# Eight-layer transformer block on one core: first attention core in groups of four heads, with the softmax sums made apart

## What was changed

In L0's core a group is four heads with strips of 32 output rows, and all 32 rows of a strip are values, so that no column of ones has room beside them. The sums are made apart: GpSimd adds the exponentials of the first three key tiles (`partial_sums`), TensorE multiplies this sum by a column of ones and the last key tile by a two-column mask (`sums`), ScalarE copies it out, and a third set of transposes turns it (`turned(g, 2)`). The addition of the two softmaxes' outputs moves from VectorE to GpSimd (`combine`). The values are read as they were loaded, without a copy into padded tiles. Both cores go by pairs of units, with two score products together; the query tile is laid out by chunk (`[P, 16, S]`), so it is loaded by four DMAs in pieces of 256 bytes; the maxima rows of a group are two DMAs, begun eight units (four steps of two) ahead of their use.

```diff
-                    for buf, src in ((w["KT"][0], "kt_d"), (w["QT"][0], "qt_d")):
-                        sp.dma_start(buf[:], w[src][0:TPB].rearrange("j p (c q) -> p j c q", q=P)).then_inc(first_in, 16)
+                    sp.dma_start(w["KT"][0][:], w["kt_d"][0:TPB].rearrange("j p (c q) -> p j c q", q=P)
+                                 ).then_inc(first_in, 16)
+                    for j in range(TPB):
+                        sp.dma_start(w["QT"][0][:, :, j * P:(j + 1) * P], w["qt_d"][j].rearrange("p (c q) -> p c q", q=P)
+                                     ).then_inc(first_in, 16)
...
-    VC = 1024 // H
-    GH = P // VC
-    NG, NP = H // GH, GH // 2
+    VC, GH, NP = 32, 4, 2
+    NG = H // GH
     MAIN = S if rope else S - 16
     SQK, SM = 64.0, 256.0
     SCALE = float(HD) ** -0.5
     NOUT = 1 if rope else 2
     NR = GH * NOUT
-    PTB = 2 * NP if rope else 3
-    UPG = TPB * NP
-    NMG = GH * TPB
-    TG, TU, TM = B * NG, B * NG * UPG, B * NG * NMG
-    EARLY = 2 if rope else 0
-    AHEAD = 2 * NMG + 2 + 2 * EARLY
+    PTB = 4 if rope else 6
+    UPG, NMG = TPB * NP, GH * TPB
     UB = NG * UPG
+    TG, TU, TM = B * NG, B * UB, B * NG * NMG
+    LEAD = 8
+    AHEAD = NMG + 2 + 2 * LEAD
...
+            V = [w["Vc"][:].rearrange("p j (h d) -> p j h d", d=HD),
+                 sb("Vc1", [P, TPB, D])[:].rearrange("p j (h d) -> p j h d", d=HD)]
+            Vd = [w["Vdc"][:].rearrange("p (h d) -> p h d", d=HD), sb("Vdc1", [P, D])[:].rearrange("p (h d) -> p h d", d=HD)]
+            ones, which = sb("ones", [P, VC]), sb("which", [P, VC])
+            psum3 = sb("psum3", [P, NP, 2, S])
+            tmp = sb("tmp", [P, TPB, GH, HD])
...
+        at_rows = {g * UPG - LEAD: g for g in range(1, TG)}
         ring, use = {}, []
-        at_rows = {rows_unit(g): g for g in range(TG) if rows_unit(g) >= 0}
         for m in range(AHEAD):
             use.append(("max", m))
-            if m % NMG == 3 and m // NMG >= 1 and rows_unit(m // NMG - 1) < 0:
-                use.append(("rows", m // NMG - 1))
-        for n in range(TU):
-            for m in range(AHEAD + 2 * n, min(TM, AHEAD + 2 * n + 2)):
-                use.append(("max", m))
+            if m == NMG + 3:
+                use.append(("rows", 0))
...
-                for i in range(GH):
-                    c, base, _ = chunk(g, i)
-                    for o in range(NOUT):
-                        row = base + 3 * HD + o
-                        sp.dma_start(QT[b % 2][row:row + 1, :, c, :],
-                                     mrow[i * NOUT + o:i * NOUT + o + 1, g % 2, :].rearrange("p (j q) -> p j q", q=P)
-                                     ).then_inc(row_in[g % 2], 16)
+                for i in range(2):
+                    c, base, _ = chunk(g, i if rope else 0)
+                    row = base + 3 * HD + (0 if rope else i)
+                    sp.dma_start(QT[b % 2][row:row + 1, c:c + NR // 2, :],
+                                 mrow[i * NR // 2:(i + 1) * NR // 2, g % 2:g % 2 + 1, :]).then_inc(row_in[g % 2], 16)
...
+            def partial_sums(G, kt):
+                for p in range(NP):
+                    n = G * UPG + kt * NP + p
+                    pool.wait_ge(exp_done, n + 1)
+                    if kt == 1:
+                        if G:
+                            pool.wait_ge(sum_mm, G)
+                        first = PT[:, (n - NP) % PTB]
+                    else:
+                        pool.wait_ge(p_added, G * 2 * NP + p + 1)
+                        first = psum3[:, p]
+                    g.tensor_tensor(psum3[:, p], first, PT[:, n % PTB], ALU.add).then_inc(p_added, 1)
+            def combine(G):
+                pool.wait_ge(b_done, G + 1)
+                c0 = G % NG * GH * HD
+                av = A[:, :, c0:c0 + GH * HD].rearrange("p j (h d) -> p j h d", d=HD)
+                g.tensor_tensor(av, av, tmp[:], ALU.add).then_inc(a_sum, 1)
...
+                for G in range(TG):
+                    b = G // NG
+                    if G % NG == 0 and b and b + 1 < B:
+                        pool.wait_ge(sT_done, b * UB)
+                        pool.wait_ge(pv_done, b * UB)
+                        load(b + 1)
+                        load_values(b + 1)
+                    partial_sums(G, 1)
+                    partial_sums(G, 2)
+                    if G:
+                        combine(G - 1)
+                combine(TG - 1)
...
-                nc.tensor.matmul(psM[:, slot, :], QT[b % 2][base:base + n, j, c, :], KT[b % 2][base:base + n, :, c, :],
+                nc.tensor.matmul(psM[:, slot, :], QT[b % 2][base:base + n, c, j * P:(j + 1) * P], KT[b % 2][base:base + n, :, c, :],
                                  start=True, stop=True).then_inc(s_done, 1)
...
-                        pe.wait_ge(a_done, g * NOUT)
-                    for i in range(2):
-                        last = nc.tensor.matmul(pd[i * VC:(i + 1) * VC, :], Vd[b % 2][:, g % NG * GH + i, :],
-                                                PT[:, n % PTB, i, :], start=True, stop=True)
+                        pe.wait_ge(b_done, g)
+                    for m in range(n + 1 - NP, n + 1):
+                        for i in range(2):
+                            r = 2 * of_unit(m)[2] + i
+                            last = nc.tensor.matmul(px[r * VC:(r + 1) * VC, :], Vd[b % 2][:, g % NG * GH + r, :],
+                                                    PT[:, m % PTB, i, :], start=True, stop=True)
...
+            def sums(g):
+                if g == 0:
+                    pe.wait_ge(const_done, 1)
+                pe.wait_ge(d_ev, g + 1)
+                pe.wait_ge(p_added, (g + 1) * 2 * NP)
+                for r in range(GH):
+                    nc.tensor.matmul(px[r * VC:(r + 1) * VC, :], ones[:], psum3[:, r // 2, r % 2, :], start=True, stop=False)
+                for r in range(GH):
+                    n = g * UPG + (TPB - 1) * NP + r // 2
+                    last = nc.tensor.matmul(px[r * VC:(r + 1) * VC, :], which[:], PT[:, n % PTB, r % 2, :], start=False,
+                                            stop=True)
+                last.then_inc(sum_mm, 1)
...
+            for n in range(0, TU, 2):
+                g, s = n // UPG, n % UPG // 2
+                scores_t(n + 2)
+                scores_t(n + 3)
+                if g and s == 3 and not rope:
+                    turned(g - 1, 1)
+                more(n)
+                values(n + 1)
+                more(n + 1)
+                if n in at_rows:
+                    maxima_rows(at_rows[n])
+                if g and rope and s == 2:
+                    turned(g - 1, 0)
+                if g and not rope:
+                    if s == 0:
+                        sums(g - 1)
+                    elif s < 3:
+                        turned(g - 1, 2 if s == 1 else 0)
...
+            def sums_out(g):
+                act.wait_ge(sum_mm, g + 1)
+                nc.scalar.activation(oT[:, 2, :], px[:], ACT.Copy).then_inc(sum_ev, 1)
...
+            def slot_free(n):
+                g, kt, p = of_unit(n)
+                act.wait_ge(pv_done, n - p + NP)
+                if rope:
+                    return
+                if kt == TPB - 1:
+                    act.wait_ge(sum_mm, g + 1)
+                else:
+                    act.wait_ge(p_added, g * 2 * NP + (kt == 2) * NP + p + 1)
...
+            def inverse(g):
+                dve.wait_ge(ot_T, 3 * g + 1)
+                if g:
+                    dve.wait_ge(b_done, g)
+                v.reciprocal(rec[:], t4[:, :, :, 0:NOUT]).then_inc(inv_done, 1)
```

More of the change, by code:

```diff
@@ L1673, in attention_core_block @@
         sb, ps = tiles_of(nc, ctx, f"ac{env.count}")
[L1674 to L1677, removed]
+        KT, QT = w["KT"] + [sb("KT1", [P, TPB, 16, P], F16)], w["QT"] + [sb("QT1", [P, 16, S], F16)]
+        if rope:
+            Vc = w["Vc"]
+            V = [sb(f"V{i}", [P, TPB, H, VC]) for i in range(2)]
+        else:
[5 more added lines that the diff above has]
+            tmp = sb("tmp", [P, TPB, GH, HD])
         PT = sb("PT", [P, PTB, 2, S])
-        oT = sb("oT", [P, NOUT, S])
-        A, tmp = sb("A", [P, TPB, D]), (None if rope else sb("tmp", [P, TPB, GH, HD]))
+        oT = sb("oT", [P, 1 if rope else 3, S])
+        A = sb("A", [P, TPB, D])
         nmax, mx = sb("nmax", [P, 2, TPB, GH, NOUT]), sb("mx", [P, 2, TPB, NR], F16)
@@ L1694, in attention_core_block @@
         sT_done, exp_done, pv_done = sem("scoresT"), sem("exp"), sem("pv")
[L1695 removed]
+        o_ev, d_ev, sum_mm, sum_ev = sem("group_ev"), sem("dca_ev"), sem("sums"), sem("sums_ev")
+        ot_T, inv_done, a_done, b_done, a_sum = (sem("group_T"), sem("inverse"), sem("attn_norm"), sem("dca_norm"),
+                                                 sem("attn_sum"))
+        p_added = sem("p_added")
+        const_done = sem("core_consts")
         block = ctx.enter_context(nc.Block())
@@ L1706, in of_unit, with maxima_of, loads @@
             return g, u // NP, u % NP
```

(182 more changed lines are left out.)

71 lines of the change are left out of this document (37 added, 34 removed).

## What the kernel has to compute

```python
def _L0_xattn_ref(x, y, ...):           # y: the context, its last 16 rows are y_dca
    q = _ln((x @ Wq + bq).reshape(b, s1, H, HD), qn_w, qn_b)
    ...
    ctx = _attn(qT, k, v)               # softmax over the first 496 keys
    ctx_dca = _attn(qT, k_dca, v_dca)   # a second softmax over the last 16
    return (ctx + DCA_WEIGHT * ctx_dca) @ Wo + bo
def _attn(q, k, v):
    s = jnp.einsum('bhqd,bhkd->bhqk', q, k) * SCALE
    p = jax.nn.softmax(s, axis=-1)
    return jnp.einsum('bhqk,bhkd->bhqd', p, v)
```

## The kernel as it stood

| | before |
|---|---|
| time, median of 3 | 3682.25 us |
| the profiled execution's own time | 3679.52 us |
| its span | 3677.7 us |
| TensorE busy | 2622.3 us (71%) |
| VectorE busy | 2358.2 us (64%) |
| ScalarE busy | 1590.1 us (43%) |
| GpSimd busy | 994.7 us (27%) |
| mean granted TensorE clock | 0.863 |

### Profiler output for the unedited kernel

How to read it: one execution, slowest core, us unless ns; L and a number is a source line. 1 busy time by engine, 2 the same in 40 slices (tenths; PEclk the granted TensorE clock), 3 DMA queues, 4 the chain that set the end, 5 groups by cost and what they waited for, 6 DMA issues and landing times. The chain is left out here.

```text
span 3677.7 us, 45536 instructions
## 1 busy us (share of the span) xinstructions
PE 2622.3 (71%) x13916; PEld 1204.5 (33%) x13916; DVE 2358.2 (64%) x4171; ACT 1590.1 (43%) x2191; POOL 994.7 (27%) x874
## 2 busy tenths in 40 slices
PE   3978998799564375276667479972978888748991
PEld 1532333344231131021112257751522222324760
DVE  6656664555735535698889766656667777455664
ACT  3534543244221134444444245541646666222870
POOL 5760000000000112476667222215640000001434
PEclk9979999799676586598899689995979999859995
DMA  3542101110000000000000167753531100111995
GB/s 130 206 152 75 58 13 58 38 35 23 3 0 9 19 0 0 1 1 0 0 0 0 46 217 238 238 168 106 227 126 70 51 8 13 76 51 61 331 314 162
DMA packets 148632, 305.96 MB, mean 83 GB/s; under 512 B 18323, under 2 KB 65439, under 8 KB 146038
## 3 DMA queue, kind: packets, MB, share of 16 engines
q1 hardware_dynamic: 125542, 223.49, 17.2%
q0 software_dynamic: 22928, 80.49, 6.7%
HBM read 210.34 MB, written 93.32 MB: 83 GB/s over the span
## 5 line engine op out<-in xcount | busy, mean ns | idle before, releaser
L1970 DVE TENSOR_REDUCE ac_nmax<-ac_M 128x1 f32<-128x512 f32 (+1 forms) x768 | 496.4, 680 | 214.8 <-PE ac_M L1822 213.1
L1951 ACT ACTIVATE ac_PT<-ac_S 128x1024 f32<-128x1024 f32 x384 | 386.1, 1017 | 184.8 <-PE ac_S L1851 182.3
L2700 PE MATMUL sc_y<-sc_hc,ident 128*128 128x512 f32 x512 | 294.1, 659 | 140.9 <-POOL sc_hc L2676 140.5
L2676 POOL TENSOR_TENSOR sc_hc<-sc_h,sc_cs 128x512 f32<-128x512 f32 x256 | 324.2, 1267 | 174.1 <-DVE sc_h L2778 170.2
L2778 DVE TENSOR_TENSOR_SCAN sc_h<-sc_dA,sc_dB 128x512 f32<-128x512 f32 x256 | 309.9, 1212 | 9.7 <-ACT sc_dA L2738 9.7
L1867 PE MATMUL ac_o<-ac_PT,ac_V 128*32 128x512 f32 (+1 forms) x1536 | 276.9, 614 | 1.0 <-ACT ac_PT L1951 0.8
L2738 ACT ACTIVATE sc_dA<-sc_dl,sc_A 128x512 f32<-128x512 f32 x256 | 176.4, 690 | 177.3 <-DVE sc_h L2778 177.3
L2700 PEld LDWEIGHTS sc_y<-sc_hc,ident 128*128 128x128 f32 x512 | 79.6, 193 | 333.5 <-POOL sc_hc L2676 330.4
L2770 DVE TENSOR_TENSOR sc_dB<-ss_du,sc_b 128x512 f32<-128x512 f32 x256 | 168.5, 659 | 15.8 <-PE sc_b L2690 15.8
L1822 PE MATMUL ac_M<-KT,QT 64*128 64x512 f16 (+1 forms) x384 | 133.5, 421 | 41.8 <-DVE ac_nmax L1970 28.6
L813 POOL DMA_INDIRECT mo_g<-normalised,mo_cur x112 | 146.3, 1306 | 61.4 <-POOL mo_cur L809 44.3
(11 more groups left out here) (482 smaller groups left out, 5866.1 us busy)
## 6 DMA issues: line engine op xcount, KB each, us to landing
slot_results<-mo_o SPq DMA_DIRECT2D x56, 512.0 KB, 4.0
mo_up<-in_w_gate SPq DMA_DIRECT2D x24, 704.0 KB, 5.5
mo_up<-in_w_up SPq DMA_DIRECT2D x24, 704.0 KB, 6.9
keys_t<-ap_kto SPq DMA_DIRECT2D x32, 512.0 KB, 2.6
queries_t<-ap_qto SPq DMA_DIRECT2D x32, 512.0 KB, 2.7
mo_up<-in_exp_up SPq DMA_DIRECT2D x32, 512.0 KB, 6.4
mo_dn<-in_exp_down SPq DMA_DIRECT2D x32, 512.0 KB, 7.2
mo_dn<-in_w_down SPq DMA_DIRECT2D x24, 512.0 KB, 7.3
```

The source lines that it names most:

```text
L1951: nc.scalar.activation(PT[:, n % PTB, :, :], psS[:, 2 * (n % 2):2 * (n % 2) + 2, :], ACT.Exp, scale=SCALE / (SQK * SQK)).then_inc(exp_done, 1)
L1970: last = v.tensor_reduce(out[:, :, 0], sc[:, 0:MAIN], AX.X, ALU.max)
L2676: nc.gpsimd.tensor_tensor(hc[:, m % RC, :], h[:, m % RH, :], cs[:, n % 2, :], ALU.mult).then_inc(hc_done, 1)
L2700: nc.tensor.matmul(py[:, c, :], env.id32[:], hc[:, m % RC, :], start=(n == 0), stop=(n == NS - 1)).then_inc(y_mm, 1)
```

## On the chip

Faster: a run takes 1.5% less time than it did.

The changed kernel takes 3627.61 us (median of 4 runs, 3624.01 to 3629.14), beside 3681.54 for the kernel before on the same chip: ratio 0.9846, 95% interval 0.9829 to 0.9864, 54 us less.

What follows compares the result with a forecast made beforehand. The two attention cores' savings or losses were taken to go straight into the time, with TensorE setting the first core's pace. Terms -69 + 8 + 5 - 15 = -71 us gave 3611 us, range 3570 to 3650.

Steps and rivals of the forecast that it cites:

- the narrower strips of the value products in L0: First core: a unit's value products fall from 1.08 us to the last core's 0.53, saving 4.4 us per four heads.
- The gain of a group: First core: net 4.3 us saved for four heads, from 22.1 us; 69 us over 16 groups.
- The rest of the change: First core, per four heads: second softmax's products save 1.0 us, output transposes 0.6, maxima rows' set 0.4; new sums add 2.1.
- the 5 that come back at its end: First core's end: some 5 us return of about 13 us spent on 16 more maxima before the first exponential.
- GpSimd's 10 us of additions: First core: four additions per group take 10 us plus 1.3 for the combination, inside 17.8 us.
- The query loads: Query loads in 256-byte pieces, wanted earlier in the batch, may cost 5 us in all.
- The longer start: Before the first exponential: 16 more maxima cost about 13 us, some 5 returning at the core's end.
- a more even spacing of the maxima: Last core: two score products together space maxima pairs evenly, shrinking VectorE's 50 us of waiting in 250; perhaps 15 us saved.

## Afterwards

### Why the prediction was right in its direction and 17 us too far

**The main cause is the narrower strips of the value products in L0.** The forecast said that a unit's four value products (a unit is two heads by 128 keys) cost 0.53 us with strips of 32 rows and 1.08 us with 64. Measured: with the strips alone put back to 64 rows the kernel took 3673.9 us instead of 3627.6, and L0's core 363.6 us, where it takes 314.0 with the change and 367.8 before. So the strips are worth 49.6 us of that core. One record takes 605 to 622 ns by the profile at either width; the difference shows only in the busy time of a group of them, 0.54 us a unit with the change for 1.08 before. The Trainium skill, "TensorEngine Tiling (Array Packing)", Overview, gives a speedup of up to 2 times where a dimension is 64 or less and of up to 4 times where it is 32 or less. The traces come near that factor of two between the widths: 0.96 us a unit with the strips put back, 0.54 with the change, a factor of 1.8.

**The gain of a group was somewhat too large.** It was put at 4.3 us for four heads, 4.4 of them from the strips and nothing net from the rest. By the starts of the exponentials a group went mostly from 21.7 to 17.9 us, 3.8 less, and with the wide strips it took 21.5. So the strips gave 3.6 us. The 1.08 us of the kernel before was a price for four records at a time; the change issues eight at a time, and eight 64-row records took 1.94 us. Sixteen groups at 3.8 are 61 us and not 69. The rest of the change (the second softmax's products, fewer transposes, the order, less the new sums) was not taken apart. With the wait named next taken away, L0's core is 70 us shorter (367.8 to 297.6), where the forecast's terms for it, 69 and the 5 that come back at its end, make 74. So that part was nearly met only because some 9 us came beside the steady groups, mostly at the core's start and end, while each group gave less.

**The first group was the step that was missed.** The forecast set GpSimd's 10 us of additions against a group of 17.8 us and found room. That holds in the steady state (four additions at 2.36 us each, and 84 us of waiting in 240). But it did not follow GpSimd's own order: ahead of the first addition stands the splitting of the output weights, which no other engine waited for before. ScalarE waited 15.8 us, and with the splitting moved to later groups the kernel took 3605.3 us, 23 less, 16.4 of them in L0's core.

**The query loads were undersized.** They were put at 5 us in all. The first maxima of L0 begin 5.3 us later, and the stretch up to L3's first maximum is 8.4 us longer. With the old layout and one transfer for each row the kernel took 3605.6 us, 21 us less; some 3.6 of these are a chance of VectorE's start in L3, told below. The loads with 256-byte pieces run at about 225 GB/s in slices where the 4 KB pieces ran at about 415, with 8,544 packets under 512 bytes for 342, and the stores of values wait behind them: 5.8 us where there was no wait, and 12.0 where there were 6.9. The Trainium skill, "DMA: Bandwidth & Descriptors", Specifications, names 512 bytes as the least size for full rate; by that rule, too, these pieces are too small, and the trace agrees. The forecast looked at the loads inside the core, not at those under the projection.

**The longer start was put too high.** It was put at 13 us with 5 returned. The time from the first maximum to the first exponential grew by 6.3 us in L0 (19.2 to 25.6). Sixteen more maxima at 0.73 us are 11.7 us, but the kernel before also stood 5.1 us there, waiting for the first maxima rows to arrive, and with more maxima to do meanwhile that wait is gone. The forecast had no term for it. In L3 the stretch kept its length (27.1 us): the maxima ahead went from 38 to 34, and the time of four was lost again in one conversion on VectorE.

**In L3 the size was about right, the cause in part.** The forecast was 15 us, from a more even spacing of the maxima; 17.7 were found, and 23 us (20.2 of them in L3) with only the order of two lines changed in the kernel before. VectorE's waiting for scores fell there from 50.3 to 36.6 us in 250, as forecast. But the same order also puts four score products side by side and makes them cheaper (174 of them took 44.3 us, then 192 took 35.0), which the forecast did not have; the two were not separated.

Together, by the profiles: -74 us were forecast for L0's core, and -53.8 came, with the wait in it; -15 for L3, and -17.7 came; +13 for the longer start, and +6.3 came; +5 for the loads, and +13.7 came (5.3 + 8.4). With 0.3 at the end of the span that is -51.2 us, by the medians -54. The total came within 17 us partly by luck: the start, put too high, covered most of what the loads took beyond their term, and what was left is about the wait that was missed.

### What to carry to other kernels

When an output has 64 rows or fewer, look at the busy time of a group of products and not at the mean of one: if strips can be halved, the sums that were held in the spare rows can be made apart and still leave a gain. Work newly given to an idle engine must be placed in that engine's own order, and its first use looked for separately from its mean load. A layout that saves small transfers inside a loop is to be paid where the tile is loaded, and there by whoever stores through the same queue.

### What was not expected of the hardware

TensorE writes the products for the maxima into two PSUM banks in turn, and VectorE reduces them. In L3 this exchange was sensitive to where the pairs of products stand: with the same instructions, moving one pair behind its neighbour took a group from 13.3 to 12.6 us.

A conversion to f16 on VectorE, 0.16 us of work, lasted 4.26 us in the changed kernel and 4.30 in the one with wide strips, at the start of L3. In both it ended 0.04 us behind GpSimd's clearing of a value tile (3.53 us). In four other traces it met the end of the same clearing, took 0.43 to 0.48 us and ended 0.03 to 0.04 us behind it, and in the one where it began first it took 0.16. The traces name no releaser for it, so why the two are tied is not shown; but it moves the time by 3.5 to 4 us from one kernel to the next.

The clock at the start of L0's core was less expected. Busy time of each engine (PE, PEld, DVE, ACT, POOL, then the granted clock), before:

```profile
220.00:229.00 9.00, 2.42 (x19) 1.76 (x18) 1.22 (x1) 1.88 (x1) 0.00 (x0) 0.50 0.29 117
229.00:248.00 19.00, 11.54 (x24) 2.28 (x23) 14.39 (x38) 1.87 (x2) 15.51 (x17) 0.50 0.76 291
```

and after:

```profile
229.00:248.00 19.00, 11.95 (x23) 2.04 (x21) 14.43 (x39) 0.00 (x0) 7.88 (x12) 0.50 0.72 218
248.00:261.00 13.00, 11.12 (x23) 2.26 (x22) 11.13 (x33) 2.78 (x3) 2.58 (x3) 0.50 0.62 180
```

In both kernels the granted clock is 0.50, the 1.2 GHz level, for all the maxima ahead of the first exponential. Before, it was 0.96 from 180 to 220 us; TensorE paused there for 1.6 and 2.6 us at the end of the projection, and for 4.5 us ahead of the first maximum. TensorE then makes only maxima and waits for VectorE's reduces, and the 16 more of them ran wholly in this stretch, which so became longer. What the lower clock costs there, no run shows.
